# One bf16 bias matmul for each pair of sequences, and the up product with its dequantizing scale

### What does this kernel compute?

```python
# token stage: neighbouring rows are fused, T = 125 rows of C = 256 remain
xp = x.reshape(B, T // 2, 2, C)
fused = jnp.einsum('btkc,ock->bto', xp, conv_w) + conv_b      # conv_b: the bias of this change
fused = _layernorm(fused, ln1_g, ln1_b)
y = jax.nn.gelu(fused + jnp.mean(xp, axis=2), approximate=False)
h = _layernorm(y, ln2_g, ln2_b)
# causal attention with one head, on layernorm(h)
scores = jnp.einsum('bsd,de,bte->bst', n, qk, n) / 16
h = h + jnp.einsum('bst,btd,de->bse', softmax(masked scores), n, ov)
# feed-forward on layernorm(h), INNER = 1024; _act_quant: 127 / clip(max|x| of the row, 1e-5), round
gate = jax.nn.silu(_bitlinear(x, w_gate))
up = _bitlinear(x, w_up)
h = h + _bitlinear(gate * up, w_down)
# _bitlinear(x, w) = einsum(_act_quant(x), _weight_quant(w)), the weights in {-1, 0, 1} times their mean
```

### What was edited?

The bias is split in three bf16 parts (top, middle, low) that stand on 96 partitions, 32 copies of each, twice side by side for the two sequences of a pair. One bf16 matmul over 512 columns adds it for a pair: at the start of the accumulation, or at its end for the first pair. The product with up takes the dequantizing scale of up along, so that the maximum, the scale and the step of u need no further factor: `u_inv` and its multiplication become one reciprocal, always on VectorE, and `q_steps` makes two vectors instead of three. The orders of the steps stay otherwise.

```diff
-    bias_parts:0 bias_rest:0 double_ln1:0 sum_x:0 stats_1:0 stats_1:1 moments_1:0 scale_1:1 scale_1:0 add_skip:0
+    bias_parts:0 bias_left:0 bias_middle:0 bias_rest:0
+    double_ln1:0 sum_x:0 stats_1:0 stats_1:1 moments_1:0 scale_1:1 scale_1:0 add_skip:0
...
-    stats_3:11 q_max:3 q_inv:3 stats_3:10 u_top:0 moments_3:5 times_up:2 u_inv:0 u_scale:0 u_max:2 u_max:1
-    inv_sum:4 u_top:1 u_top:2 add_att:8 u_inv:1 stats_3:8 times_up:3 add_att:9 stats_3:9 hT_hi:7 u_max:3
-    moments_3:4 neg_max:6 times_up:4 u_top:3 q_max:5 u_inv:3 u_inv:2 q_inv:5 u_max:4 u_scale:3 norm_3:8 u_scale:2
+    stats_3:11 q_max:3 q_inv:3 stats_3:10 u_top:0 moments_3:5 times_up:2 u_scale:0 u_max:2 u_max:1
+    inv_sum:4 u_top:1 u_top:2 add_att:8 u_scale:1 stats_3:8 times_up:3 add_att:9 stats_3:9 hT_hi:7 u_max:3
+    moments_3:4 neg_max:6 times_up:4 u_top:3 q_max:5 u_scale:3 u_scale:2 q_inv:5 u_max:4 norm_3:8
...
-        bias_ones = sb("bias_ones", [2 * BIAS_COPIES, T], F32R)
+        bias_ones = sb("bias_ones", [BIAS_PARTS * BIAS_COPIES, T], BF16)
...
-        bias_c = sb("bias_c", [2 * BIAS_COPIES, C])
-        bias_hi = sb("bias_hi", [2 * BIAS_COPIES, C], F32R)
-        bias_rows = sb("bias_rows", [2 * BIAS_COPIES, C], F32R)
+        bias_c = sb("bias_c", [BIAS_PARTS * BIAS_COPIES, C])
+        bias_left = sb("bias_left", [BIAS_PARTS * BIAS_COPIES, C])
+        bias_mid = sb("bias_mid", [BIAS_PARTS * BIAS_COPIES, C], BF16)
+        bias_rows = sb("bias_rows", [BIAS_PARTS * BIAS_COPIES, PAIR, C], BF16)
...
             def bias_parts(_):
                 dve.wait_ge(loaded["bias"], 16)
-                dve.tensor_copy(bias_hi[:, :], bias_c[:, :]).then_inc(signal("bias_parts", 0), 1)
+                dve.tensor_copy(bias_rows[:, :, :], bias_c[:, :].rearrange("p (n c) -> p n c", n=1).broadcast_to(
+                    [BIAS_PARTS * BIAS_COPIES, PAIR, C])).then_inc(signal("bias_parts", 0), 1)
+
+            def bias_left_of(_):
+                dve.wait_ge(*done("bias_parts", 0))
+                dve.tensor_tensor(bias_left[:, :], bias_c[:, :], bias_rows[:, 0, :],
+                                  ALU.subtract).then_inc(signal("bias_left", 0), 1)
+
+            def bias_middle(_):
+                dve.wait_ge(*done("bias_left", 0))
+                dve.tensor_copy(bias_mid[:, :], bias_left[:, :]).then_inc(signal("bias_middle", 0), 1)
 
             def bias_rest(_):
-                dve.wait_ge(*done("bias_parts", 0))
-                dve.tensor_copy(bias_rows[0:BIAS_COPIES, :], bias_c[0:BIAS_COPIES, :])
-                rest = slice(BIAS_COPIES, 2 * BIAS_COPIES)
-                dve.tensor_tensor(bias_rows[rest, :], bias_c[rest, :], bias_hi[rest, :].bitcast(F32),
-                                  ALU.subtract).then_inc(signal("bias_rest", 0), 1)
+                dve.wait_ge(*done("bias_middle", 0))
+                middle = slice(BIAS_COPIES, 2 * BIAS_COPIES)
+                low = slice(2 * BIAS_COPIES, 3 * BIAS_COPIES)
+                for n in range(PAIR):
+                    dve.tensor_copy(bias_rows[middle, n, :], bias_mid[middle, :])
+                    last = dve.tensor_tensor(bias_rows[low, n, :], bias_left[low, :], bias_mid[low, :], ALU.subtract)
+                last.then_inc(signal("bias_rest", 0), 1)
 
...
-                for step, w in ((step_gate, w_step[0:T, 0:1]), (step_up, w_step[0:T, 1:2]),
-                                (step_quant, w_mean[0:T, 1:2])):
+                for step, w in ((step_gate, w_step[0:T, 0:1]), (step_up, w_step[0:T, 1:2])):
                     last = dve.tensor_scalar(step[0:T, pair(p)], q_top[0:T, pair(p)], w, None, ALU.mult)
                 last.then_inc(signal("q_steps", p), 1)
...
             def times_up(i):
                 dve.wait_ge(*done("silu", i))
                 dve.wait_ge(*done("make_up", i))
-                dve.tensor_tensor(u[0:T, i % U_BUFS, :], u[0:T, i % U_BUFS, :], up_ps[0:T, :],
-                                  ALU.mult).then_inc(signal("times_up", i), 1)
+                dve.wait_ge(*done("q_steps", i // PAIR))
+                dve.scalar_tensor_tensor(out=u[0:T, i % U_BUFS, :], in0=up_ps[0:T, :], scalar=step_up[0:T, i:i + 1],
+                                         in1=u[0:T, i % U_BUFS, :], op0=ALU.mult,
+                                         op1=ALU.mult).then_inc(signal("times_up", i), 1)
 
             def u_max_of(i):
                 dve.wait_ge(*done("times_up", i))
...
 
             def u_top_of(i):
                 dve.wait_ge(*done("u_max", i))
-                dve.wait_ge(*done("q_steps", i // PAIR))
-                dve.tensor_scalar(u_top[0:T, i:i + 1], u_max[0:T, i:i + 1], step_up[0:T, i:i + 1], QUANT_FLOOR,
+                dve.tensor_scalar(u_top[0:T, i:i + 1], u_max[0:T, i:i + 1], 1.0 / QUANT_TOP, QUANT_FLOOR / QUANT_TOP,
                                   ALU.mult, ALU.max).then_inc(signal("u_top", i), 1)
 
-            def u_inv_of(i):
+            def u_scale_of(i):
                 dve.wait_ge(*done("u_top", i))
-                dve.reciprocal(u_inv[0:T, i:i + 1], u_top[0:T, i:i + 1]).then_inc(signal("u_inv", i), 1)
-
-            def u_scale_of(i):
-                dve.wait_ge(*done("u_inv", i))
-                dve.tensor_scalar(u_scale[0:T, i:i + 1], u_inv[0:T, i:i + 1], step_quant[0:T, i:i + 1], None,
-                                  ALU.mult).then_inc(signal("u_scale", i), 1)
+                dve.reciprocal(u_scale[0:T, i:i + 1], u_top[0:T, i:i + 1]).then_inc(signal("u_scale", i), 1)
 
             def down_step(i):
                 dve.wait_ge(*done("u_top", i))
-                dve.tensor_scalar(step_down[0:T, i:i + 1], u_top[0:T, i:i + 1], w_step[0:T, 2:3], None,
+                dve.tensor_scalar(step_down[0:T, i:i + 1], u_top[0:T, i:i + 1], w_mean[0:T, 2:3], None,
                                   ALU.mult).then_inc(signal("down_step", i), 1)
 
             def u_round(i):
...
...
             def conv(p):
                 bank = take_bank("conv", p)
+                def add_bias(start):
+                    pe.wait_ge(*done("bias_rest", 0))
+                    pe.wait_ge(filled, 1)
+                    return pe.matmul(bank[0:T, :], bias_ones[:, :], bias_rows[:, :, :].rearrange("p n c -> p (n c)"),
+                                     start=start, stop=not start)
+
+                if p:
+                    add_bias(True)
                 for n in range(PAIR):
                     dst = bank[0:T, n * C:(n + 1) * C]
                     pe.wait_ge(loaded[f"xT{p}" if p else f"first_xT{n}"], 16)
                     for j in range(KC):
                         if j % (KC // 2) == 0:
                             pe.wait_ge(loaded[f"conv_w{j // (KC // 2)}"], 16)
-                        pe.matmul(dst, xT[:, PAIR * p + n, j, :], conv_sb[:, j, :], start=(j == 0), stop=False)
-                    pe.wait_ge(*done("bias_rest", 0))
-                    pe.wait_ge(filled, 1)
-                    last = pe.matmul(dst, bias_ones[:, :], bias_rows[:, :], start=False, stop=True)
+                        last = pe.matmul(dst, xT[:, PAIR * p + n, j, :], conv_sb[:, j, :],
+                                         start=(p == 0 and n == 0 and j == 0),
+                                         stop=(p > 0 and n == PAIR - 1 and j == KC - 1))
+                if not p:
+                    last = add_bias(False)
                 last.then_inc(signal("conv", p), 1)
```

More of the change, by code:

```diff
@@ L29 @@
 BIAS_COPIES = 32
+BIAS_PARTS = 3
 HN_BUFS = 2
@@ L81 @@
     shift_a:6 u_max:0 add_att:10 times_up:1 add_att:11 stats_a:14 stats_a:15 neg_max:4 moments_a:7 hT_hi:6
-    stats_3:11 q_max:3 q_inv:3 stats_3:10 u_top:0 moments_3:5 times_up:2 u_inv:0 u_scale:0 u_max:2 u_max:1
-    inv_sum:4 u_top:1 u_top:2 add_att:8 u_inv:1 stats_3:8 times_up:3 add_att:9 stats_3:9 hT_hi:7 u_max:3
-    moments_3:4 neg_max:6 times_up:4 u_top:3 q_max:5 u_inv:3 u_inv:2 q_inv:5 u_max:4 u_scale:3 norm_3:8 u_scale:2
+    stats_3:11 q_max:3 q_inv:3 stats_3:10 u_top:0 moments_3:5 times_up:2 u_scale:0 u_max:2 u_max:1
+    inv_sum:4 u_top:1 u_top:2 add_att:8 u_scale:1 stats_3:8 times_up:3 add_att:9 stats_3:9 hT_hi:7 u_max:3
+    moments_3:4 neg_max:6 times_up:4 u_top:3 q_max:5 u_scale:3 u_scale:2 q_inv:5 u_max:4 norm_3:8
     q_max:4 neg_max:7 q_inv:4 times_up:5 inv_sum:6 q_scale:4 inv_sum:7 copy_pT:6 u_max:5 u_top:4 u_top:5
[L86 to L91, removed]
+    times_up:6 u_scale:4 u_max:6 stats_3:12 u_top:6 u_scale:5 u_scale:6 stats_3:13 times_up:7 moments_3:6 u_max:7
+    stats_3:15 down_step:3 u_top:7 u_scale:7 times_up:8 stats_3:14 u_max:8 down_step:2 moments_3:7
+    times_up:9 q_max:6 u_top:8 q_inv:6 u_max:9 u_scale:8 times_up:10 u_top:9 u_max:10 copy_qT:6 u_scale:9 u_top:10
+    u_scale:10 times_up:11 q_max:7 q_inv:7 u_max:11 times_up:12 u_top:11 u_max:12 times_up:13 u_scale:11 u_top:12
+    u_max:13 down_step:9 u_top:13 u_scale:12 times_up:14 u_max:14 u_scale:13 times_up:15 u_top:14
+    down_step:10 u_max:15 u_top:15 u_scale:14 u_scale:15 down_step:14 u_round:15 u_round:14 add_ffn:9
```

(29 more changed lines are left out.)

### Where does the old version spend its time?

How to read it: one execution, slowest core, us unless ns; L and a number is a source line. 1 busy time by engine, 2 the same in 40 slices (tenths; PEclk the granted TensorE clock), 3 DMA queues, 4 the chain that set the end, 5 groups by cost and what they waited for, 6 DMA issues and landing times.

```text
span 145.6 us, 3051 instructions; the slowest of 8 cores (143.4 to 145.6 us)
## 1 busy us (share of the span) xinstructions
PE 139.2 (96%) x870; PEld 113.5 (78%) x870; DVE 126.4 (87%) x345; ACT 107.7 (74%) x197; POOL 106.7 (73%) x197
## 2 busy tenths in 40 slices
PE   7699999999999999999899999999999999999991
PEld 7567676777779988998878787877977778878990
DVE  5063498999998996998999999999899999999981
ACT  3000807485859695699989999999999999998910
POOL 7008998555589936784964888958999999899560
PEclk9999999999999999999999999999999999999999
DMA  3999999940000000000000000113012303339344
GB/s 59 266 287 307 311 358 328 329 166 0 0 2 0 5 2 0 2 5 0 0 0 0 7 0 0 36 38 77 0 29 59 59 5 74 72 75 246 105 126 159
DMA packets 12729, 13.08 MB, mean 90 GB/s; under 512 B 9221, under 2 KB 9919, under 8 KB 12330
## 3 DMA queue, kind: packets, MB, share of 16 engines
q1 hardware_dynamic: 12662, 12.87, 31.0%
q10 hardware_dynamic: 52, 0.03, 0.1%
HBM read 8.75 MB, written 2.05 MB: 74 GB/s over the span
## 4 chain that ended last, share of the span: by engine, by line
PE 80%; DVE 8%; DMA 4%; issue 3%; ACT 2%; SPq 0%; DVEq 0%
PE ring L1153 22%; PE gate_ps L1285 10%; PE up_ps L1285 10%; PE ring L1306 10%; PE ring L1184 8%; DMA xT<-in_x_turned 4%; PE ring L1156 3%; PE ring L1256 3%; PE ring L1276 3%; PE ring L1238 3%; PE ring L1165 3%; PE ring L1176 2%; PE ring L1248 1%; PE ring L1215 1%; PE ring L1195 1%
## 5 line engine op out<-in xcount | busy, mean ns | idle before, releaser
L1153 PE MATMUL ring<-conv_sb,xT 128*125 128x256 f32 x128 | 33.2, 404 | 1.3 <-DMA xT<-in_x_turned 1.3
L1153 PEld LDWEIGHTS ring<-conv_sb,xT 128*125 128x125 f32 x128 | 23.8, 196 | 6.1 <-DMA xT<-in_x_turned 1.6
L1059 DVE TENSOR_TENSOR u<-u,up_ps 125x1024 f32<-125x1024 f32 x16 | 19.4, 1212 | 0.5 <-PE up_ps L1285 0.4
L1064 DVE TENSOR_REDUCE u_max<-u 125x1 f32<-125x1024 f32 x16 | 19.2, 1206 | 0.0
L479 POOL TENSOR_TENSOR rstd<-mv,neg_half 125x2 f32<-125x2 f32 x22 | 16.4, 752 | 3.4 <-DVE mv L844 3.1
L722 ACT ACTIVATE u<-gate_ps,step_gate 125x1024 f32<-125x1024 f32 x16 | 18.0, 1126 | 0.4 <-PE gate_ps L1285 0.3
L1285 PE MATMUL up_ps<-w_tern,qT 128*125 128x512 bf16 x64 | 16.5, 380 | 0.3 <-DVE qT L1046 0.3
L1285 PE MATMUL gate_ps<-w_tern,qT 128*125 128x512 bf16 x64 | 16.5, 380 | 0.0
L563 POOL TENSOR_SCALAR u<-u,u_scale 125x1024 f32<-125x1024 f32 x14 | 15.8, 1129 | 0.3 <-DVE u_scale L1079 0.3
L1306 PE MATMUL ring<-w_tern,uT 128*125 128x256 bf16 x128 | 16.0, 273 | 0.0
L1306 PEld LDWEIGHTS ring<-w_tern,uT 128*125 128x125 bf16 x128 | 14.2, 137 | 1.1
(11 more groups left out here) (150 smaller groups left out, 381.1 us busy)
## 6 DMA issues: line engine op xcount, KB each, us to landing
xT<-in_x_turned SPq DMA_DIRECT2D x7, 500.0 KB, 10.4
out_rows<-rows SPq DMA_DIRECT2D x7, 224.0 KB
w_raw<-in_w_gate SPq DMA_DIRECT2D x1, 1024.0 KB, 13.1
w_raw<-in_w_up SPq DMA_DIRECT2D x1, 1024.0 KB, 16.0
w_raw<-in_w_down SPq DMA_DIRECT2D x1, 1024.0 KB, 17.9
conv_sb<-in_conv_w SPq DMA_DIRECT2D x2, 256.0 KB, 5.4
xT<-in_x_turned SPq DMA_DIRECT2D x2, 250.0 KB, 5.7
vec<-in_ln SPq DMA_DIRECT2D x1, 256.0 KB, 8.4
```

The source lines that it names most:

```text
L1059: dve.tensor_tensor(u[0:T, i % U_BUFS, :], u[0:T, i % U_BUFS, :], up_ps[0:T, :], ALU.mult).then_inc(signal("times_up", i), 1)
L1064: dve.tensor_reduce(u_max[0:T, i:i + 1], u[0:T, i % U_BUFS, :], AX_X, ALU.max, apply_absolute_value=True).then_inc(signal("u_max", i), 1)
L1153: pe.matmul(dst, xT[:, PAIR * p + n, j, :], conv_sb[:, j, :], start=(j == 0), stop=False)
```

### How long did it take before?

| | before |
|---|---|
| time, median of 3 runs | 146.86 us (146.63 to 146.87) |
| profiled execution, its own time | 147.44 us |
| its span, slowest core (all cores) | 145.6 us (143.4 to 145.6) |
| TensorE matmul busy | 139.2 us, 96% |
| VectorE busy | 126.4 us, 87% |
| ScalarE busy | 107.7 us, 74% |
| GpSimd busy | 106.7 us, 73% |
| granted TensorE clock | full in all 40 slices |
| chain that ended last, by engine | PE 80%, DVE 8%, DMA 4%, issue 3%, ACT 2% |

### What was expected?

TensorE was taken to bound the kernel almost throughout, VectorE hardly less full. About 1.8 of 3.2 us relief reaches the first product with up and the second stage cancels: 146.86 - 1.8 = 145.1 us, range 143.7 to 146.4.

### What happened to the run time?

About level: a run takes 0.47% less time than it did.

The changed kernel takes 146.51 us (median of 22 runs) where the kernel before takes 147.2 us (22 runs); the ratio is 0.9953 with a 95% interval of 0.9931 to 0.9974. It is faster by about 0.7 us (0.4 to 1.0 us by the interval), where 1.8 us were forecast.

What follows compares the result with a forecast made beforehand.

Steps and rivals of the forecast that it cites:

- That TensorE bounds the kernel where the change acts, with VectorE hardly less full: From 20 to 76 us, TensorE busy 55.06 and VectorE 52.56 of 56.00 us, so freed bias matmul time lies on the path.
- The relief of 3.2 us, from the bias matmuls' own rows: First stage, before 56.3 us: 16 bias matmuls of 0.31 us (4.96 us) become eight of 0.22 us (1.72 us).
- That about 1.8 us reach the first product with up: End of first stage: VectorE gains only from its 3.44 us idle, about half counted as waits on TensorE; about 1.8 us arrive.
- That the bias preparation on VectorE is free: At about 8 to 11 us: preparation grows by about 1.5 us while VectorE waits for the first convolution; nothing charged.
- That in the second stage all cancels, and that TensorE does not wait for what changes in front of GpSimd's rounding: Second stage: VectorE loses 1.3 us of multiplications, gains 1.0 us over 16 products; GpSimd's ten dropped multiplications do not delay TensorE.
- The strongest counter-case: Second stage: scalar form on 125x1024 slower by 0.2 us each, most of 3.2 us added, 147.6 us; chance of slower 0.08.

### Why was the prediction wrong?

**The main cause.** The change relieves TensorE, but VectorE, whose order stays, sets how long the first stage lasts once TensorE is ahead. From VectorE's first skip sum to TensorE's first product with up it takes 58.36 to 58.42 us on seven of the eight cores of the changed kernel (59.20 to 60.78 us before), and with the bias matmuls left out altogether, 1.8 us less for TensorE, still 58.37 to 58.60 us. On the eighth core of the changed kernel one VectorE step took 0.94 us longer, and there it is 59.46 us. So of about 6 us that TensorE was relieved of, 1.4 us reached the start of the second stage in the two profiled executions (74.95 to 73.56 us on the mean of the cores), and 0.7 us of that were given back behind it: 0.34 us in the second stage and 0.34 us at the end.

**That TensorE bounds the kernel where the change acts, with VectorE hardly less full.** Right for the kernel before. VectorE's 3.44 us of idle time from 20 to 76 us was the right limit to look at.

**The relief of 3.2 us, from the bias matmuls' own rows.** Too low by half. Start to start, a sequence of the convolution with its bias went from 2.23 to 1.84 us. The 0.31 us of the old bias matmul did not hold the 0.19 us of gaps that stood around it: eight passes to it took 1.92 us, and take 1.73 us now. The miss had no effect on the time, as TensorE waits for VectorE now.

**That about 1.8 us reach the first product with up.** It was 1.4 us on the mean of the cores. The kind was right, the term was too large. The forecast counted about half of VectorE's idle time as waits on TensorE; on the slowest core they were 2.3 of 3.44 us, yet less arrived. Part of the 1.4 us is luck besides. A step of VectorE (the scaling in the second layernorm) takes 1.42 us instead of 0.48 us on cores where GpSimd begins a subtraction over 128x512 just before it; that was so on five of eight cores before and on one in the changed kernel. Between cores alike the stage became 1.0 us shorter (59.20 to 59.50 us before, 58.36 to 58.42 us changed). So this term was 0.4 us too large by the mean and 0.8 us by cores alike.

**That the bias preparation on VectorE is free.** On the mean the first skip sum moved from 14.94 to 15.04 us, so it cost at most 0.1 us there.

**That in the second stage all cancels, and that TensorE does not wait for what changes in front of GpSimd's rounding.** This step failed in kind. With the new product, scale and step of u alone, and the bias as before, the kernel took 147.53 us against 146.9 us, ratio 1.0046 (1.0011 to 1.0080), and from the first product with up to the last down group each core took 63.91 to 63.97 us instead of 63.55 to 63.63 us. With the bias part alone it stayed 63.55 to 63.58 us. The product itself was sized right, 1212 to 1271 ns. (The two rows named for it give 0.06 us only with a time for each element; the two forms with a scalar, 1271 and 469 ns, give 1.04 ns.) But most of the 0.34 us is not the product. The small multiplications that fall away stood in front of GpSimd's rounding of u (here one on VectorE, line 1079, for which GpSimd waited 0.32 us), and without them the rounding begins earlier, just before a normalization on VectorE (step `norm_3`). Core 4 before, then core 4 changed:

```profile
99.61 0.40 DVE L866 TENSOR_SCALAR n<-rows,mv,rstd 125x256 f32<-125x256 f32 x1
...
99.79 1.21 POOL L563 TENSOR_SCALAR u<-u,u_scale 125x1024 f32<-125x1024 f32 x1 [0.32 <-DVE u_scale L1079]
```

```profile
99.00 1.12 POOL L558 TENSOR_SCALAR u<-u,u_scale 125x1024 f32<-125x1024 f32 x1
...
99.05 1.21 DVE L873 TENSOR_SCALAR n<-rows,mv,rstd 125x256 f32<-125x256 f32 x1
...
101.34 0.37 ACT L669 ACTIVATE probs<-ring,neg_max 125x125 f32<-125x125 f32 x1 [0.40 <-DVE neg_max L984]
```

VectorE's step takes 1.21 us instead of 0.40 us, ScalarE then waits 0.40 us for VectorE, and its copy of the attention weights comes late to TensorE. The step takes 1.21 to 1.24 us on all 44 cores read of the six kernels with the new product, and 0.40 or 0.41 us on all 12 of the two kernels without it. TensorE's middle matmuls, in the chain before and changed, and the weight load that waited for ScalarE:

```profile
108.25 0.86 PE ring L1256 x4
```

```profile
106.32 1.12 PE ring L1268 x4
```

```profile
106.31 0.72 PEld L1268 LDWEIGHTS ring<-v_sb,pT 125*125 125x125 f32 x4 [0.45 <-ACT pT L677]
```

They took 1.12 us instead of 0.86 us. At a second place TensorE fills up's PSUM tensor again as soon as VectorE's product has read it, and there the longer product costs about 0.1 us: the matmuls in the chain take 1.05 us instead of 0.96 us. These 0.26 and 0.09 us are the 0.34 us. The rows show this sequence; a kernel with the longer product and without the overlap was not run.

The busy share hid this: TensorE is busy 53.98 of 54.00 us from 76 to 130 us, and was 53.99 us before. The Trainium skill, page "Perfetto Trace Analysis", section "Identifying the Most-Contended Engine", says that matmul busy time is not a good measure of how close TensorE is to its limit, because of pipelining. The trace agrees, twice over: 37.42 of 37.50 us before held 0.2 us of gaps around the bias matmul in each sequence, and a stage grew by 0.34 us with the share unchanged.

**Not in the prediction at all: the end.** From the start of the last down group to the end of the span it takes 6.25 us instead of 5.91 us. It is 5.91 to 6.66 us over all kernels with the new bias part, 5.83 to 6.03 us before and 5.84 to 6.00 us with the new product alone. The work after the last matmul is the same; only stores are left. From 118 to 130 us the DMA engines' share is 0.35 to 0.47 on the eight cores before and 0.53 to 0.72 in the changed kernel, at 68 to 89 and 82 to 106 GB/s. The changed kernel is ahead by then, so the work in that window is not quite the same; but with the bias part alone a core that moved 68 GB/s had a share of 0.46, where four before with 68 GB/s had 0.35 or 0.36, so transfers take longer there. What in the bias part makes it so stays open; no run here tells it.

The strongest counter-case, a slow new form at 0.2 us more each, did not come: it was 0.06 us.

### What carries over to other kernels?

When two engines are both nearly full, relief of one is worth at most what the other can pull ahead, and the start of the next stage tells how much came through: follow a few fixed points in the timelines of all cores, not one core's span, and compare cores alike. Do not cancel a gain of small instructions against a loss in long ones by busy time: a small instruction that goes lets its neighbours start elsewhere, and here that put a long GpSimd instruction on top of a VectorE step at a cost of 0.8 us. And an instruction's price is the distance from start to start of what follows it, as gaps can stand around it that its own row does not hold.

### What was not expected of the hardware?

- A VectorE instruction can take as long as the GpSimd instruction that began just before it. The scaling over 125x256 took 0.48 or 0.49 us where it began first and 1.41 to 1.43 us where GpSimd's subtraction over 128x512 had begun 0.13 us before (27 cores); the normalization over 125x256 took 0.40 and 1.21 us in the same way. Where VectorE began first, GpSimd's subtraction took 1.35 us instead of 1.26 us.
- An f32r bias matmul of 64 partitions between float32 matmuls cost 0.19 us in gaps beside its own 0.31 us. One bf16 matmul with three parts on 96 partitions and 512 columns cost 0.22 us for a pair, and eight passes take 1.73 us beside it as they do without any bias matmul (32 in 6.91 us).
- One core of the changed kernel, the slowest, took 59.46 us where the others took 58.4 us. Its TensorE waited 3.16 us for VectorE before the fifth pair, and its granted clock in that stretch is 0.84 (the row below, third from last), so part of it ran at the lower level of 1.2 GHz instead of 2.4 GHz. The other seven waited 1.38 to 1.83 us and stayed at 1.00. The Trainium skill, page "TensorE: Matmul & The Clock Gate", section "HAM oscillation — how this bites in real kernels", describes waits between groups of matmuls, there for DMA, after which the array starts slow again; this core agrees. But it does not follow each time, and the clock is not what made the core late: it is the one with the slow VectorE step. With bias matmuls and the rounding of the third weight both left out, a core waited 3.15 us, kept 1.00 and still took 58.85 us, where the cores without the slow VectorE step took 57.89 to 58.12 us. With the bias matmuls alone left out all eight cores waited 1.83 or 1.84 us; four had 0.84 to 0.87 from 20 to 30 us and took 58.58 to 58.60 us, the others 1.00 and 58.37 or 58.38 us, so the lower level cost 0.2 us.

```profile
20.00:30.00 10.00, 6.84 (x29) 5.70 (x29) 9.84 (x29) 6.49 (x10) 6.83 (x9) 0.84 0.99 335
```

- Such losses of clock are more frequent with the change. In the 16 executions behind the ratio, 37 of the 128 spans of a core have a mean clock under 0.99, and the slowest core is one of them in 10 of the 16; of the kernel before it is 8 of 200, and of the kernel with the new product alone 0 of 32. So relief of an engine that then waits can cost clock.
